# Third layer of a graph network: half of the self product ahead of the aggregation, transposed rows split ahead of the rows

**Trace summary.** How to read it: one execution, slowest core, us unless ns; L and a number is a source line. 1 busy time by engine, 2 the same in 40 slices (tenths; PEclk the granted TensorE clock), 3 DMA queues, 4 the chain that set the end, 5 groups by cost and what they waited for, 6 DMA issues and landing times.

```text
span 110.9 us, 1967 instructions
## 1 busy us (share of the span) xinstructions
PE 102.9 (93%) x729; PEld 82.9 (75%) x729; DVE 80.0 (72%) x201; ACT 66.6 (60%) x144; POOL 27.2 (25%) x26
## 2 busy tenths in 40 slices
PE   5969799989999999999799999999999999989990
PEld 2336585547449996777799998889999988869890
DVE  2899993698999363997968698994563859953241
ACT  4764068999928831499999605778934576422200
POOL 2000000049700000000044940179940019800000
PEclk9999999999999999999999999999999999999999
DMA  2999999500064000000000000000000000000014
GB/s 70 286 368 372 361 381 386 208 4 3 0 199 182 0 0 6 0 0 0 0 0 0 6 0 0 0 0 6 0 3 0 6 0 0 0 0 0 0 49 146
DMA packets 5001, 8.43 MB, mean 76 GB/s; under 512 B 1152, under 2 KB 1408, under 8 KB 4992
## 3 DMA queue, kind: packets, MB, share of 16 engines
q1 hardware_dynamic: 4704, 7.79, 20.2%
q10 hardware_dynamic: 288, 0.52, 1.3%
HBM read 7.79 MB, written 0.52 MB: 75 GB/s over the span
## 4 chain that ended last, share of the span: by engine, by line
PE 60%; DVE 25%; ACT 8%; issue 3%; DMA 2%; ACTq 0%; DVEq 0%
PE bank L785 15%; PE bank L851 5%; PE bank L990 5%; PE bank L998 5%; PE bank L1023 5%; PE bank L768 4%; PE bank L889 3%; DVE dst_hot L477 3%; DVE src_hot L477 3%; ACT w_l L366 3%; PE bank L817 3%; PE bank L958 3%; ACT w_l L374 2%; PE bank L806 2%; DVE h_low L471 2%
## 5 line engine op out<-in xcount | busy, mean ns | idle before, releaser
L246 POOL TENSOR_TENSOR w_low<-w_l,w_high 128x512 fp32r<-128x512 f32 x12 | 16.3, 1355 | 34.1 <-ACT w_high L343 22.4
L785 PE MATMUL bank<-src_w,dst_hot 128*128 128x256 bf16 x136 | 23.7, 275 | 0.0
L785 PE MATMUL bank<-src_hot,dst_hot 128*128 128x256 bf16 x68 | 18.7, 275 | 0.0
L302 ACT ACTIVATE src_w<-src_hot,ew_lo 128x256 bf16<-128x256 bf16 x34 | 15.1, 564 | 0.0
L785 PEld LDWEIGHTS bank<-src_w,dst_hot 128*128 128x128 bf16 x136 | 13.1, 96 | 2.2
L768 PE MATMUL bank<-dst_hot,src_hot 128*128 128x256 bf16 x68 | 9.1, 283 | 2.0 <-DVE src_hot L477 1.9
L768 PEld LDWEIGHTS bank<-dst_hot,src_hot 128*128 128x128 bf16 x68 | 6.4, 99 | 6.0 <-DVE src_hot L477 4.4
L366 ACT ACTIVATE w_l<-prod,tu 128x256 f32<-128x256 f32 x16 | 7.1, 495 | 2.1 <-DVE zmax L618 2.1
L251 POOL TENSOR_TENSOR mat_low<-cnt_mean,mat_high 128x512 fp32r<-128x512 f32 x1 | 1.3, 1283 | 27.0 <-ACT mat_high L399 27.0
L958 PE MATMUL bank<-wx,probs 128*128 128x65 f32 x64 | 7.8, 270 | 0.0
L785 PEld LDWEIGHTS bank<-src_hot,dst_hot 128*128 128x128 bf16 x68 | 7.0, 102 | 1.1
(11 more groups left out here) (188 smaller groups left out, 239.2 us busy)
## 6 DMA issues: line engine op xcount, KB each, us to landing
w_l<-in_w SPq DMA_DIRECT2D x1, 1024.0 KB, 8.2
w_l<-in_ws SPq DMA_DIRECT2D x1, 1024.0 KB, 12.0
probs<-in_ws_T SPq DMA_DIRECT2D x1, 1024.0 KB, 12.5
w_l2l<-in_wl_T SPq DMA_DIRECT2D x1, 1024.0 KB, 11.5
w_l<-in_w_T SPq DMA_DIRECT2D x1, 1024.0 KB, 13.4
w_l<-in_wr_T SPq DMA_DIRECT2D x1, 1024.0 KB, 5.3
rows_s<-in_rows SPq DMA_DIRECT2D x1, 794.0 KB, 9.7
x<-in_x ACTq DMA_DIRECT2D x2, 256.0 KB, 3.1
```

What stands on the lines that cost most here:

```text
L246: nc.gpsimd.tensor_tensor(w_part[1][:, k], raw[:, k], w_part[0][:, k].bitcast(F32), ALU.subtract).then_inc(S[low_ok], 1)
L302: last = nc.scalar.activation(src_w[2][:, g, :, i], src_hot[:, g, :, i], ACT.Copy, scale=ew_lo32[:, 2 * g + i:2 * g + i + 1])
L785: last = nc.tensor.matmul(halves(2)[:, half, :], dst_hot[:, e // 2, half * P:(half + 1) * P, e % 2], src_w[part][:, e // 2, :, e % 2], sta ...
```

**Old kernel.**

| what | us |
|---|---|
| median of 3 runs (lowest to highest) | 112.88 (112.79 to 113.01) |
| the profiled execution, and its span | 112.71, 110.9 |
| TensorE matmul busy, VectorE, ScalarE, GpSimd | 102.9, 80.0, 66.6, 27.2 |
| aggregation of the third layer, L851, first to last matmul | 72.72 to 76.34 |
| self product, L990, then aggregate product, L998 | 76.34 to 82.09 to 87.83 |
| transposes back, L1005, 8 of 0.11 us each between starts | 90.41 to 91.44 |
| edge tiles 23 to 33, L785, behind the transposes | 91.44 to 98.9 |

**Reference program.**

```python
h = jnp.maximum(_layernorm(x, axis=-1), 0.0)
# third layer
agg = jax.ops.segment_sum(h[src], dst, num_segments=N)
deg = jax.ops.segment_sum(jnp.ones_like(dst, jnp.float32), dst, num_segments=N)
mean_nb = agg / jnp.maximum(deg, 1.0)[:, None]
y = jax.nn.relu(mean_nb @ W_l.T + b_l + h @ W_r.T)
mu = jnp.mean(y, axis=0)
var = jnp.mean((y - mu) ** 2, axis=0)
x = x + (y - mu) * jax.lax.rsqrt(var + EPS) * gamma + beta
h = jnp.maximum(_layernorm(x, axis=-1), 0.0)
# fourth layer
msgs = h[dst] * edge_weight[:, None]
x = x + jax.ops.segment_sum(msgs, src, num_segments=N) @ weight.T
```

**Change tried.** On TensorE one more edge tile (19) is weighed ahead of the aggregation instead of behind the aggregate product, and the first two of the four feature tiles of the self product move ahead of the aggregation, with their waits for the split transposed rows. On ScalarE the casts of the transposed rows stand ahead of the cast of the rows and of the first cast of a weight tile. On VectorE the subtractions of the transposed rows stand ahead of the split of the rows. The work itself is the same.

```diff
--- before.py
+++ after.py
@@ -403,11 +403,11 @@
 
             first_deviation(2, 2)
             layernorm_act(2)
-            split_h(2)
-            split_wl(0, 1)
             for j in range(2):
                 act.wait_ge(S["h2T_pe"], j + 1)
                 nc.scalar.copy(xT_part[0][:, 2 * j:2 * j + 2, :], halves(4 + j)).then_inc(S["h2T_hi"], 1)
+            split_h(2)
+            split_wl(0, 1)
             for j in range(2):
                 split_wl(2 * j + 1, min(2 * j + 3, KT))
                 act.wait_ge(S["agg2_pe"], j + 1)
@@ -978,18 +978,24 @@
 
             weigh_edges(10, 18)
             transpose_h(2, "h2T_pe")
-            weigh_edges(18, 19)
-            aggregate_T(2, (0, 1), "agg2_pe")
+            weigh_edges(18, 20)
             pe.wait_ge(S["h2T_hi"], 2)
             pe.wait_ge(S["h2T_lo"], 2)
             pe.wait_ge(S["wr_hi"], KT)
             pe.wait_ge(S["wr_lo"], KT)
-            for m in range(KT):
-                for k in range(KT):
-                    for i, (x_part, part) in enumerate(THREE):
-                        last = nc.tensor.matmul(bank[4 + m][:, 0:N], w_part[part][:, k, m * P:(m + 1) * P], xT_part[x_part][:, k, :],
-                                                start=(k + i == 0), stop=False)
-            last.then_inc(S["l2r_pe"], 1)
+
+            def project_self(a, b):
+
+                for m in range(a, b):
+                    for k in range(KT):
+                        for i, (x_part, part) in enumerate(THREE):
+                            last = nc.tensor.matmul(bank[4 + m][:, 0:N], w_part[part][:, k, m * P:(m + 1) * P], xT_part[x_part][:, k, :],
+                                                    start=(k + i == 0), stop=False)
+                return last
+
+            project_self(0, 2)
+            aggregate_T(2, (0, 1), "agg2_pe")
+            project_self(2, KT).then_inc(S["l2r_pe"], 1)
             pe.wait_ge(S["agg2_lo"], 2)
             pe.wait_ge(S["wl_lo"], KT)
             for m in range(KT):
@@ -998,7 +1004,7 @@
                         last = nc.tensor.matmul(bank[4 + m][:, 0:N], wl_part[part][:, k, m * P:(m + 1) * P], agg2T_part[x_part][:, k, :],
                                                 start=False, stop=(k == KT - 1 and i == 2))
                 last.then_inc(S["l2_pe"], 1)
-            weigh_edges(19, 23)
+            weigh_edges(20, 23)
             for m in range(KT):
                 pe.wait_ge(S["y_ok"], m + 1)
                 for t in range(NT):
```

**After the run.** New time over old: 1.0185, so slower.

The changed kernel takes 114.98 us (114.67 to 115.32) against 112.89 us before, the ratio is 1.0185, 95% interval 1.0149 to 1.0221: slower by about 2.1 us. The span of its profile is 113.5 us against 110.9. Two single runs further down, each over 1.5% above the quickest of its kernel, count in the medians given but not in the ratios.

A forecast was written before the change was run, and what follows sets the result against it. From the third layer on TensorE was taken to set the end, waiting for a late batch norm. About 2.8 us of delay less 0.5 us absorbed by the transposes made 2.3 us slower: 115.2 us, range 114.5 to 115.9.

The forecast's parts named there:

- In front of the aggregation nothing is won: TensorE ahead of the third layer's aggregation: it waits some 0.6 us for the transposed rows instead of 0.45 us.
- The aggregate about 3.6 us later: TensorE's aggregation, behind half of the self product (2.87 us), ends at about 79.9 instead of 76.3 us.
- The scaling passes the delay on to the batch norm: Edge-tile scaling behind the aggregate's cast: ScalarE's ends near 85.0 instead of 81.3 us, VectorE's near 86.9 instead of 83.2.
- First batch statistics 2.8 us later: VectorE's first batch statistics, at 84.06 us before with 0.84 us of slack, start some 2.8 us later.
- The batch norm cannot catch up: ScalarE and VectorE hand over each feature tile in 1.44 us, 6.36 us in all, without slack; last tile near 93.2.
- The transposes absorb 0.5 us: TensorE's last two transposes had been about 0.5 us behind the batch norm, which absorbs that much of the delay.
- The other side: Batch norm catches up by its idle times, TensorE never waits for it, the 0.45 us wait goes: 112.4 us; faster 0.03.

**Why the prediction was right.**

The forecast was 115.2 us, 114.5 to 115.9; measured were 114.98. The main cause of the 2.1 us: half of the self product ahead of the aggregation makes the aggregate 3.8 us later, and ScalarE and VectorE, which take their lists in order, come 3.8 us later to the scaling of edge tiles that stands between the aggregate's split and the batch norm; about 2 us of that are slack, the rest TensorE waits at the transposes back. The kernel before with ten more scalings put there, into a buffer that nobody reads, 4.0 us of delay and nothing else changed, took 115.35 us against 113.20, ratio 1.0193; the change had 1.0185. The new order of the splits is not the cause: with TensorE's part of the change alone, and the splits of the transposed rows where they were, the kernel took 1.0227 times as long as before.

- **In front of the aggregation nothing is won: right.** The forecast was a wait of 0.6 us for the transposed rows in place of 0.45 us for the low rows. It was 0.72 us. With edge tile 19 put back behind the aggregate product that wait became 1.41 us and the time stayed at 115.03 us against 113.12, as TensorE then waited 0.67 us less for the normalised tiles.
- **The aggregate about 3.6 us later: right, 3.8.** Its second cast starts at 80.84 us, before at 76.38; with the 0.68 us by which this profile is late from the start, that is 3.78 us. The low rows never held it up: they were done at 77.52 us, and TensorE loads the first of them at 78.14.
- **The scaling passes the delay on to the batch norm: right.** ScalarE's ten scalings end 3.79 us later (85.78 against 81.31, less 0.68). With six of them and VectorE's first pass put ahead of the aggregate's casts, and TensorE's order left as changed, the kernel took 113.63 us against 113.12, and TensorE's waits for the normalised tiles fell from 1.66 to 0.17 us. Of the 0.5 us that stayed, some 0.3 may be the longer wait in front (0.73 against 0.45 us).
- **First batch statistics 2.8 us later: too much, 2.58.** VectorE's pass behind the scalings was put at the 1.77 us of before; it took 1.49. The scalings in front of it ended 0.1 us later than forecast, which took back a part of this.
- **The batch norm cannot catch up: this step missed by 0.2 us.** From the first statistics to the last normalised tile it took 6.15 us (87.32 to 93.47) and not 6.36. The handover of 1.44 us for each feature tile was TensorE's pace, four groups of 12 matmuls; left to themselves ScalarE and VectorE need 1.37 us (the statistics start at 87.32, 88.68 and 90.05), so each tile but the first came a little quicker and 0.21 us of the delay were caught up.
- **The transposes absorb 0.5 us: right.** The last tile is normalised 2.37 us later (93.47 against 90.42, less 0.68) and the last transpose ends 1.85 us later (93.97 against 91.44, less 0.68). The sum by the traces is 2.58 - 0.21 - 0.52 = 1.85 us where 2.3 had been forecast; the medians differ by 2.09. The two quickest runs of the changed kernel, 114.67 and 114.77 us, both at a mean granted clock of 1.00, lie 1.8 to 1.9 us above the median of before; the other 0.2 us is in line with scatter between runs, such as the 0.68 us that the profiled run, of 115.32 us, lost ahead of the third layer. So it is partly chance that the median came as near to the forecast as 0.2 us.
- **The other side, 112.4 us with the batch norm catching up by its idle times, was not near.** There are idle times there, but ScalarE and VectorE wait for each other in them: ScalarE 0.71 us in each feature tile for VectorE's statistics, VectorE 0.72 us for ScalarE's second activation. The chain through both is the limit.

**What to carry to other kernels.**

Work moved ahead of a producer delays everything that stands in the in-order lists behind its consumers, also work that has nothing to do with it; follow each list from the late result to the next point where the busiest engine waits for it. Where that engine merely gets other work ahead of a wait, count what the wait is for: a filler moved from one gap to another gains nothing. Filler on the helping engines should stand in front of a cast that waits, as far as the wait has room, and not behind it: here ScalarE's wait for the aggregate was 3.42 us in the changed kernel, and six scalings of 2.74 us in all went into it.

**What the runs showed of the hardware.**

VectorE and GpSimd held each other up here for about as long as the other's instruction still ran. VectorE's first scaling pass, 2560 elements from two tiles on chip, and GpSimd's adds of 512 elements, also from tiles on chip, in the timeline of the kernel before:

```profile
77.61 1.67 DVE L483 TENSOR_TENSOR src_w<-src_hot,ew_part 128x2560 bf16<-128x2560 bf16 x1
...
78.00 2.43 POOL L264 TENSOR_TENSOR x<-x,rows_s 128x512 f32<-128x512 f32 x1
```

and in that of the changed kernel:

```profile
82.03 1.29 POOL L264 TENSOR_TENSOR x<-x,rows_s 128x512 f32<-128x512 f32 x1
82.07 2.59 DVE L483 TENSOR_TENSOR src_w<-src_hot,ew_part 128x2560 bf16<-128x2560 bf16 x1
...
83.46 2.36 POOL L264 TENSOR_TENSOR x<-x,rows_s 128x512 f32<-128x512 f32 x1
```

Before, VectorE was first, its pass took 1.67 us (an earlier GpSimd instruction ran beside it until 77.93), and the add that began 0.39 us later lasted 2.43 us, though an add that comes first takes 1.29: 1.14 us more, where the pass had 1.28 left. After, the add was first by 0.04 us and took 1.29, and the pass lasted 2.59; the next add lasted 2.36 in its turn. The pass at L494, of the same shape, took 1.77 us before, where its start overlapped the last of these adds, and 1.49 us after, where GpSimd was idle: these 0.28 us are the main reason why the first batch statistics came 0.2 us earlier than forecast. The lengthened pass of 2.59 us was 1.10 us longer than one alone, where the add ahead of it had 1.25 left. The Trainium skill, page "SBUF — State Buffer", section "SBUF: two separate sides", says that the port pair which the two engines share is an exclusive lock, which whoever starts first holds for the whole instruction, when the VectorE operation has two inputs in SBUF, the memory on chip, and the GpSimd operation reads SBUF, as both do here. The trace agrees to within 0.15 us, with 2.59 and 1.49 us for one shape of the pass.

A scaling on ScalarE of 256 elements took 0.50 us into a contiguous buffer (the added scalings that nobody reads) and 0.56 us into every second element of the kernel's edge tiles, from the same source. Back to back that is 0.40 us for each of ten (77.00 to 81.01) against 0.43 (81.01 to the activation that follows them at 85.30), the reason why eight of them were a smaller delay than meant.
